# A vision block's first transfers spread over three DMA queues and reordered

**Profile.** One profiled execution on the slowest core, in us unless ns is written; L12 is line 12 of the kernel. 1 busy time (PEld: TensorE's weight loads), 2 busy tenths in 40 slices (PEclk: granted clock), 3 DMA queues, 4 the chain that ended last, 5 costly groups with the idle time before them and its releaser, 6 DMA issues.

```text
span 226.4 us, 4428 instructions
## 1 busy us (share of the span) xinstructions
PE 210.7 (93%) x1233; PEld 175.2 (77%) x1237; DVE 127.0 (56%) x311; ACT 110.2 (49%) x199; POOL 91.9 (41%) x94
## 2 busy tenths in 40 slices
PE   7999999979999999999999999999999999999900
PEld 3678646844778868889899999999999999999900
DVE  2683866645877357987654565454555555555300
ACT  4684556958776243623533545433545533453500
POOL 0000699969980151051662344433244433022340
PEclk9999999999967999999999999999999999999995
DMA  6999940998679311000322322112222212212222
GB/s 181 322 357 396 409 190 2 324 350 276 232 240 220 52 46 52 0 23 3 69 50 46 46 46 46 18 30 46 46 46 46 23 26 43 23 23 28 23 23 23
DMA packets 16939, 25.18 MB, mean 111 GB/s; under 512 B 1600, under 2 KB 13120, under 8 KB 16800
## 3 DMA queue, kind: packets, MB, share of 16 engines
q1 hardware_dynamic: 12080, 18.99, 24.5%
q0 software_dynamic: 4704, 6.03, 16.9%
q10 hardware_dynamic: 144, 0.01, 0.0%
HBM read 20.31 MB, written 4.72 MB: 111 GB/s over the span
## 4 chain that ended last, share of the span: by engine, by line
PE 81%; DVE 6%; DMA 5%; issue 2%; ACT 1%; POOL 1%; SPq 1%; DVEq 0%; ACTq 0%; POOLq 0%
PE bank L992 15%; PE bank L993 14%; PE bank L994 14%; PE bank L1234 6%; PE bank L1081 6%; PE bank L1096 3%; DMA out_rows<-y_w,scatter_idx 3%; PE bank L1047 3%; PE bank L1012 2%; PE bank L1013 2%; PE bank L1007 2%; DMA w_raw<-in_w 2%; PE bank L1206 2%; PE bank L1119 2%; PE bank L1000 2%
## 5 line engine op out<-in xcount | busy, mean ns | idle before, releaser
L371 POOL DMA_INDIRECT out_rows<-y_w,scatter_idx x19 | 30.3, 1594 | 65.4 <-ACT y_w L537 59.0
L992 PE MATMUL bank<-w2e_hi,hT_hi 128*128 x152 | 44.5, 293 | 0.1
L994 PE MATMUL bank<-w2e_hi,hT_lo 128*128 x152 | 43.0, 283 | 0.0
L993 PE MATMUL bank<-w2e_lo,hT_hi 128*128 x152 | 43.0, 283 | 0.0
L920 DVE TENSOR_TENSOR hpre<-bank,be_bc 128x512 f32<-128x512 f32 x38 | 26.1, 691 | 26.8 <-PE bank L994 25.4
L577 DVE TENSOR_TENSOR hT_lo<-hT_raw,hT_hi 128x512 fp32r<-128x512 f32 x38 | 26.1, 691 | 16.4 <-ACT hT_hi L530 16.4
L992 PE MATMUL bank<-w1e_hi,xg_hi 128*128 x76 | 30.4, 400 | 0.7 <-DVE xg_lo L577 0.7
L343 POOL DMA_INDIRECT xg<-xn_rows,gather_idx x19 | 19.8, 1041 | 25.3 <-DVE scatter_idx L805 10.3
L993 PE MATMUL bank<-w1e_lo,xg_hi 128*128 x76 | 29.8, 392 | 0.0
L994 PE MATMUL bank<-w1e_hi,xg_lo 128*128 x76 | 29.7, 391 | 0.0
L992 PEld LDWEIGHTS bank<-w2e_hi,hT_hi 128*128 128x128 f32 x152 | 29.1, 192 | 0.2 <-issue 0.2
(11 more groups left out here) (182 smaller groups left out, 350.2 us busy)
## 6 DMA issues: line engine op xcount, KB each, us to landing
w1e_raw<-in_we SPq DMA_DIRECT2D x4, 1024.0 KB, 11.9
w2e_raw<-in_we SPq DMA_DIRECT2D x4, 1024.0 KB, 9.6
x_raw<-in_xT SPq DMA_DIRECT2D x12, 256.0 KB, 5.0
be_bc<-in_be SPq DMA_DIRECT2D x1, 2048.0 KB, 8.8
out_rows<-h SPq DMA_DIRECT2D x2, 512.0 KB, 7.0
xn_rows<-xn SPq DMA_DIRECT2D x2, 512.0 KB, 6.8
w2e_lo<-in_we POOLq DMA_DIRECT2D x2, 512.0 KB, 7.7
w_raw<-in_w SPq DMA_DIRECT2D x6, 128.0 KB, 4.6
```

What stands on the lines that cost most here:

```text
L371: nc.gpsimd.indirect_dma_start(out=out[:, :], out_offset=bass.IndirectOffsetOnAxis(ap=scatter_idx[:, j:j + 1], axis=0), in_=y_w[:, j % 2, ...
L992: T.matmul(dst, st_hi, mv_hi, start=first, stop=False)
L993: T.matmul(dst, st_hi, mv_lo, start=False, stop=False)
L994: return T.matmul(dst, st_lo, mv_hi, start=False, stop=last)
```

**Timings so far.**

| what | value |
|---|---|
| time, median of 3 | 231.47 us (231.25 to 232.58) |
| profiled execution | 228.19 us, span 226.4 us |
| TensorE busy | 210.7 us, 93% of the span |
| VectorE, ScalarE, GpSimd busy | 127.0, 110.2, 91.9 us |
| chain that ended last: TensorE | 81% of the span |
| chain that ended last: DMA | 5% |
| DMA | 25.18 MB, mean 111 GB/s |

**Computes.**

```python
h = silu(patches @ W1 + b1) @ W2 + b2          # 1024 tokens, 768 -> 256 -> 256
z = layernorm(h)
Bu = (z @ B_w.T) @ C_w.T                       # scan of 16 tokens a sequence
scan[t] = sum over i < t of decay**(t-1-i) * Bu[i]      # decay = sigmoid(log_decay)
h = h + sigmoid(z @ gate_w.T + gate_b) * scan
z = layernorm(h)
probs = softmax(gelu(z @ rW1 + rb1) @ rW2 + rb2)        # 4 experts, the top 2 taken
h = h + sum over the 2 of probs[e] * (gelu(z @ We1[e] + be1[e]) @ We2[e] + be2[e])
```

**Patch.** The six slices of W1 are issued from ScalarE's queue, ahead of its first function; the sync engine issues the six slices of x, then the attention matrices, then W2. The small vectors are issued from GpSimd's queue. TensorE's opening matmuls on zeros become eight instead of ten.

```diff
@@ sync engine @@
             for k in range(KC):
                 sp.dma_start(x_raw[:, k, half(0)], xT[k, :, half(0)]).then_inc(x_in[k], 16)
-                sp.dma_start(w1_raw[:, k, :], w1[k * P:(k + 1) * P, :]).then_inc(x_in[k], 16)
-            sp.dma_start(w2_raw[:, :, :], w2.rearrange("(c p) n -> p c n", p=P)).then_inc(w2_in, 16)
             sp.dma_start(bw_raw[0:S, :], bw[:, :]).then_inc(attn_in, 16)
             sp.dma_start(cw_raw[0:S, :], cw[:, :]).then_inc(attn_in, 16)
             sp.dma_start(gw_raw[:, :, :], gw.rearrange("(c p) n -> p c n", p=P)).then_inc(attn_in, 16)
+            sp.dma_start(w2_raw[:, :, :], w2.rearrange("(c p) n -> p c n", p=P)).then_inc(w2_in, 16)
@@ GpSimd @@
+            nc.gpsimd.dma_start(vec[:, :], vecs[:, :]).then_inc(vec_in, 16)
             pool.wait_ge(cst_in, 32)
@@ ScalarE @@
-            act.dma_start(vec[:, :], vecs[:, :]).then_inc(vec_in, 16)
+            for k in range(KC):
+                act.dma_start(w1_raw[:, k, :], w1[k * P:(k + 1) * P, :]).then_inc(x_in[k], 16)
@@ TensorE @@
             pe.wait_ge(zero_ok, 1)
-            keep_warm(10)
+            keep_warm(8)
             for k in range(KC):
                 embed(0, k)
             set_up()
```

**Forecast.** TensorE's chain of waits was taken to bound the kernel; ScalarE's later start-up replaces the transfer as limit, moving the second slice's corrections from 8.28 to 8.5 us: +0.2 us, from 231.47 to 231.7 us, range 229.8 to 233.6.

**Effect.** Change in run time: +1.5%.

The kernel after takes 233.49 us (median of 6, 231.90 to 236.03) against 231.62 us before (median of 6, 229.46 to 234.85). The ratio is 1.0153 with a 95% interval of 1.0092 to 1.0214, so it is slower, by about 3.5 us.

What follows compares the result with a forecast made beforehand.

Steps and rivals of the forecast that it cites:

- What bounds the kernel: Whole kernel: TensorE's chain of waits sets the end, almost without a break from the second slice of the embedding's contraction.
- The second slice lands about 1 us sooner: Start, W1 and x transfers: issuing over two queues lands the second slice about 1 us sooner, taking the transfer off the path.
- ScalarE's start-up: Start, ScalarE: six issues end near 3.5 us, table load near 4.8; this replaces the transfer as the limit.
- The decay's function runs at about 4.8 us, if the vector is there by then: ScalarE's first function: moves from 3.74 to about 4.8 us, provided the vector from GpSimd's queue has landed.
- The second slice's corrections start at 8.5 us, +0.2 us in all: TensorE's start: first slice's corrections at 7.1 us, second's at 8.5 against 8.28, so +0.2 us in sum.
- The strongest way to slower: TensorE idle, then slow: TensorE's start: idle 4.7 to 6.2 us, then sixteen matmuls 0.2 us slower each, 234.7 us; slower by over 1%: 0.21.
- What the change does for the attention matrices: Attention matrices' transfers: their change ends no wait of TensorE now, priced at nothing.

**Why the prediction failed.**

The prediction was 231.7 us, no change; measured were 233.49 us and a ratio of 1.0153, slower. The main cause is the start: with W1 on a queue of its own beside the sync engine's, the small vectors, for which ScalarE's first function waits, land at 6.77 us instead of 3.7, and TensorE, idle meanwhile, takes its first slices at half pace. It reaches the attention set-up at 18.80 us instead of 14.94, 3.86 us later, and at 42 us the delay is still the same. Taking one piece of that away, by moving ScalarE's wait for the vectors behind its six slices, started the set-up 2.00 us earlier and brought the ratio from 1.0153 to 1.0020 (0.9966 to 1.0074).

- **What bounds the kernel.** Right: TensorE's chain passes a late start on unshortened. Its waits for others between the set-up and 42 us are as before.
- **"The second slice lands about 1 us sooner", and the transfer leaves the path.** The landing was wrong, the path was right. Two queues moved the same 2.48 MB in the first 10 us as one. They only put more under way at once: a slice of x was under way for 7.5 us instead of 4.3 (medians), and with ScalarE's wait for the vectors moved behind the slices the second slice was ready at 6.74 us instead of 6.23. TensorE did not wait for it there, as ScalarE's start-up ended later. With the vectors put back on ScalarE's queue, ahead of W1, it did: the second slice of W1 landed at 9.1 us, and the kernel took 235.00 us. The Trainium skill says (DMA: Bandwidth & Descriptors, "Issuing engines are not separate DMA queues") that transfers started by different engines run on the same 16 DMA engines and interleave, and that only the sequencer's time to issue is saved. The trace agrees on both: the bytes are the same, and the issues of the first slices end at 3.7 us instead of 6.3.
- **"The decay's function runs at about 4.8 us, if the vector is there by then."** This is the step that failed, and its condition was never priced, though the function had already waited 1.30 us for the vectors before the change. The six issues ended at 3.71 us and the table load at 5.02, close to the forecast 3.5 and 4.8, but the vectors landed at 6.77. GpSimd's queue is not slow by itself: with the vectors alone moved there, they landed at 4.70 us and the set-up started at 14.98. With W1 and x on the two other queues as well they came late.
- **"The second slice's corrections start at 8.5 us, +0.2 us in all."** The corrections are the matmuls that need the rests of x and W1. The delay at the set-up was 3.86 us. ScalarE's start-up alone was sized well: without the wait for the vectors the first slice's corrections started at 7.18 us (forecast 7.1), and at full pace the 34 matmuls from there to the set-up would have ended about 0.3 us late, as they took 8.04 us with the vectors alone moved. The kernel after began them at 9.10 us, 2 us behind the forecast, and took 9.70 us for them, 1.66 us too long. These two terms, the wait and the pace, are the miss. The 2.00 us are from single profiled executions, and the vectors do not always land equally late: with a subtraction moved in the middle of the kernel and the same start, they came at 6.23 us and the set-up began at 17.83.
- **The strongest way to slower: TensorE idle, then slow.** This came true in part. TensorE stood idle from 4.8 to 7.87 us, and behind that the first correction took 0.71 us instead of 0.50 and seven matmuls and part of an eighth ran at 0.43 us, together about the 1.66 us, not the sixteen that would have made 3.2. It was given as a rival beside the forecast, and it should have been in the sum, since the forecast itself had TensorE idle for 1.5 us with fewer opening matmuls. With twenty opening matmuls instead of eight, the slices ran at 0.23 us and the set-up began at 16.57; the time of that kernel, 233.33 us and a ratio of 1.0108 (0.9996 to 1.0219), does not settle what it is worth.
- **What the change does for the attention matrices.** Right that it was worth nothing: the set-up did not wait for them before, and does not after.

Not separated: the new order on the sync engine's queue from the second queue itself, as every run with W1 on ScalarE's queue had both; and the two opening matmuls fewer, which were not put back alone. Nor do start and time agree exactly: with the wait for the vectors away the time fell by about 3.1 us for 2.00 us of start, within the scatter of the measurement, so a part of the 3.5 us from the middle of the kernel is not excluded.

**What to carry to other kernels.**

When the start is limited by when data lands, do not count on a second queue for bandwidth: here it added none in the first 10 us, it put more transfers under way at once, and the first pieces landed later. Try keeping what is needed first alone in flight (the single queue of the kernel before came nearest to it), and ask of every engine what its very first instruction waits for: a 12 KB vector held up a 200 us chain here. And if a change lets TensorE pause before a dense stretch, price the slow matmuls behind the pause together with the pause.

**What the runs showed of the hardware.**

- The pace of TensorE after a pause. In the kernel after it was idle for 3.10 us and then took 0.43 us for 512 columns, the 1.2 GHz level, until 12.8 us, and 0.23 from then on, at the 2.4 GHz level. The profile's granted clock reads 1.00 over all of this, so this loss is seen in the length of a matmul and not in that column. With ScalarE's wait for the vectors moved behind the slices TensorE idled for only 1.64 us, until 6.04, and was slow too, until 10.86 us; there the column does show it, with 0.50 from 8 to 10 us. The Trainium skill (TensorE: Matmul & The Clock Gate, "Wait — 56ns, not 53.3ns?") gives 426.7 ns from start to start at 512 columns cold and 215.7 warm; the trace agrees with the first, and its 0.23 us lies a little above the second.
- The small vectors took 3.0 us to land from ScalarE's queue, 3.4 from GpSimd's beside one busy queue, and 4.9 to 5.6 beside two (four profiles, 5.47 in the kernel after). Issued first on ScalarE's queue, at 0.72 us, they took 2.9 us even with W1 behind them and x on the other queue.
- VectorE's subtraction in the middle of the kernel (the rest of an expert weight, both inputs in SBUF) took 1.22 us, or, beside a running batch of GpSimd's, 3.96 to 3.98 us in four profiles and 2.58 in one, ending about 1.1 us behind the batch (62.50 and 61.42 us in the kernel with the vectors alone on GpSimd's queue). In the kernel before, where VectorE's took 1.22, one of GpSimd's eight took 1.78 us instead of 0.74. The Trainium skill (SBUF — State Buffer, "Who interferes with whom") describes the port pair that the two share as an exclusive lock, counts a VectorE instruction with two SBUF inputs among those that contend for it, and says that issue order decides who blocks. The trace agrees in kind, but in those five profiles VectorE ended only behind the whole batch and not behind a single instruction of it.
